# Output matmuls of causal attention issued two batches behind the scores, with six buffers for g

**Trace summary.** One profiled execution on the slowest core, in us unless ns is written; L12 is line 12 of the kernel. 1 busy time (PEld: TensorE's weight loads), 2 busy tenths in 40 slices (PEclk: granted clock), 3 DMA queues, 4 the chain that ended last, 5 costly groups with the idle time before them and its releaser, 6 DMA issues.

```text
span 1156.1 us, 24025 instructions; the slowest of 8 cores (1146.7 to 1156.1 us)
## 1 busy us (share of the span) xinstructions
PE 967.8 (84%) x8267; PEld 503.4 (44%) x8288; DVE 885.9 (77%) x929; ACT 782.2 (68%) x960; POOL 240.5 (21%) x189
## 2 busy tenths in 40 slices
PE   1578998999899999899989989987876587978777
PEld 1466554555455455455445545442222233433333
DVE  5595999899899999999999999998895343333422
ACT  2466788788788788878878878887771344353444
POOL 1002113312403501331240330143000303030300
PEclk9999999899899899999989989996568799999899
DMA  9760200200200020020020000009901000303011
GB/s 223 193 214 13 29 2 1 29 2 1 29 1 2 2 28 2 2 28 2 2 29 2 2 2 1 2 20 177 152 1 55 19 18 19 128 1 128 1 73 73
DMA packets 41556, 49.37 MB, mean 43 GB/s; under 512 B 26336, under 2 KB 31584, under 8 KB 41184
## 3 DMA queue, kind: packets, MB, share of 16 engines
q0 software_dynamic: 31760, 13.63, 10.2%
q1 hardware_dynamic: 9680, 34.20, 8.9%
HBM read 53.07 MB, written 8.39 MB: 53 GB/s over the span
## 4 chain that ended last, share of the span: by engine, by line
PE 62%; DVE 16%; issue 10%; ACT 7%; DMA 3%; POOL 1%; DVEq 0%; ACTq 0%; POOLq 0%
PE ps L284 37%; PE ps L285 22%; DVE pool_e L697 7%; ACT pool_e L547 4%; DMA pool_w<-W_attn 3%; DVE stats L651 2%; PE ps L323 1%; ACT pool_e L549 1%; ACT pool_e L578 1%; PE ps L440 1%; DVE pool_kt L634 1%; POOL msum L604 1%; DVE pool_e L662 1%; PE ps L358 1%; DVE pool_e L690 1%
## 5 line engine op out<-in xcount | busy, mean ns | idle before, releaser
L547 ACT ACTIVATE pool_e<-ps 128x1024 bf16<-128x1024 f32 x544 | 530.2, 1026 | 143.1 <-PE ps L285 120.7
L697 DVE SCALAR_TENSOR_TENSOR pool_e<-pool_e 128x1024 bf16<-128x1024 bf16 x512 | 610.6, 1240 | 17.8 <-ACT pool_e L547 10.2
L284 PE MATMUL ps<-pool_w,pool_l 128*128 128x256 bf16 (+1 forms) x2111 | 281.3, 284 | 20.7 <-DMA pool_w<-W_attn 14.1
L604 POOL TENSOR_TENSOR msum<-msum 128x65 f32<-128x65 f32 x120 | 138.3, 1152 | 589.8 <-DVE msum L639 575.4
L285 PE MATMUL ps<-pool_e,pool_kv 128*64 128x512 bf16 (+3 forms) x1472 | 216.3, 357 | 53.3 <-DVE pool_e L697 42.7
L284 PEld LDWEIGHTS ps<-pool_w,pool_l 128*128 128x128 bf16 x2112 | 197.1, 100 | 99.7 <-issue 68.4
L285 PE MATMUL ps<-pool_q,pool_kt 64*128 64x512 bf16 (+3 forms) x1472 | 191.2, 350 | 18.7 <-ACT pool_e L547 9.0
L284 PE MATMUL ps<-pool_e,pool_l 128*128 128x512 bf16 x501 | 122.6, 390 | 33.5 <-ACT pool_e L578 25.5
L285 PEld LDWEIGHTS ps<-pool_e,pool_kv 128*64 128x64 bf16 x1472 | 75.1, 112 | 164.1 <-issue 159.8
L578 ACT ACTIVATE pool_e<-ps,b_sb 128x512 bf16<-128x512 f32 x128 | 83.8, 687 | 82.7 <-PE ps L284 82.5
L285 PEld LDWEIGHTS ps<-pool_q,pool_kt 64*128 64x128 bf16 x1472 | 58.5, 98 | 125.3 <-issue 121.2
(11 more groups left out here) (58 smaller groups left out, 667.6 us busy)
## 6 DMA issues: line engine op xcount, KB each, us to landing
pool_av<-x_nat SPq DMA_DIRECT2D x16, 1024.0 KB, 5.8
pool_kv<-x_nat SPq DMA_DIRECT2D x16, 512.0 KB, 5.7
pool_w<-W_attn POOLq DMA_DIRECT2D x24, 256.0 KB, 6.8
y<-pool_kt SPq DMA_DIRECT2D x8, 512.0 KB, 3.4
y<-pool_kv SPq DMA_DIRECT2D x8, 512.0 KB, 3.4
pool_l<-W_proj POOLq DMA_DIRECT2D x2, 1024.0 KB, 16.5
pool_l<-V POOLq DMA_DIRECT2D x2, 1024.0 KB, 30.4
pool_l<-U POOLq DMA_DIRECT2D x2, 1024.0 KB, 42.4
```

Of the source, the lines that this page charges most:

```text
L284: return tensor.matmul(o, l, r, skip_group_check=True, start=st, stop=sp)
L547: j = scalar.activation(eb[N % 4], S, AF.Relu)
L604: gpsimd.tensor_add(msum[:, j, :], msum[:, j, :], msum[:, j - 1, :]).then_inc(s_ms, 1)
L697: vector.scalar_tensor_tensor(g, e, G_LIN, e, ALU.add, ALU.mult).then_inc(s_g, 1)
```

**Timings so far.**

- median of 3 runs: 1156.13 us (1155.68 to 1157.13)
- the profiled execution: 1157.66 us
- its span on the slowest core: 1156.1 us (cores 1146.7 to 1156.1)
- busy over the span: TensorE 84%, VectorE 77%, ScalarE 68%, GpSimd 21%
- chain that ended last: TensorE 62%, VectorE 16%, issue 10%, ScalarE 7%

**Task.**

```python
def polymax(x):                       # X_INT = -100, Y_INT = 1, DIVISOR = 1000
    lin  = where((x >= -100) & (x <= 0), (1 / -100) * x + 1, 0)
    poly = where(x > 0, x ** 2 + 1, 0)
    return (poly + lin) / 1000

x = x + attn(layernorm(x))            # 16 heads of 64; 4 sequences of 4096 x 1024
#   att = polymax(where(causal, q @ k.T / 8, -inf)); y = (att @ v) @ W_proj
x = x + ffn(layernorm(x))             # gelu((x @ U1) @ V1 + b1) @ U2 @ V2 + b2
```

**Change tried.** The output matmuls of a step are issued two steps (one pass of the loop) later, four steps behind the scores. The buffers of g become six; the two new ones lie in a part of `pool_w` that is unused during attention. VectorE's wait for a free g buffer and its evacuation of a finished group move by two steps with it. The buffers of e stay four.

```diff
         gb = [view(pool_e, 8192 + 2048 * i, BF16, [128, 2, 512]) for i in range(4)]
+        gb += [view(pool_w, 2048 * i, BF16, [128, 2, 512]) for i in range(2)]
...
-                               gb[N % 4][:, h, o:o + n], s["first"], True, (0, h * 64))
+                               gb[N % 6][:, h, o:o + n], s["first"], True, (0, h * 64))
...
-            for N in range(0, NP * NS + 2, 2):
+            for N in range(0, NP * NS + 4, 2):
...
-                if N >= 2:
-                    attend(N - 2)
-                    attend(N - 1)
+                if N >= 4:
+                    attend(N - 4)
+                    attend(N - 3)
...
-            for N in range(NP * NS + 3):
+            for N in range(NP * NS + 5):
...
-                    if N >= 4:
-                        vector.wait_ge(s_av, N - 3)
-                    e, g = eb[N % 4], gb[N % 4]
+                    if N >= 6:
+                        vector.wait_ge(s_av, N - 5)
+                    e, g = eb[N % 4], gb[N % 6]
...
-                if N >= 3 and STEPS[(N - 3) % NS]["last"]:
-                    finish_group((N - 3) // NS * 4 + STEPS[(N - 3) % NS]["c"])
+                if N >= 5 and STEPS[(N - 5) % NS]["last"]:
+                    finish_group((N - 5) // NS * 4 + STEPS[(N - 5) % NS]["c"])
```

**Forecast.** The prediction took VectorE's own work as the floor of the attention stage, with TensorE's waits on the path. Savings of 23 us from 200 to 860 us plus 2 to 3 us earlier gave 1130 us, range 1115 to 1147 us.

**After the run.** Change in run time: -2.5%.

The changed kernel takes 1128.32 us (median of 4 runs, 1127.64 to 1128.63) against 1155.91 us: a ratio of 0.9752, 95% interval 0.9723 to 0.9781, 27.6 us less. The profiled execution took 1128.25 us, its slowest core 1126.7 us (cores 1120.0 to 1126.7). Medians are over all runs of a kernel, while ratios leave out runs in which the cores of one die had a lower clock and took longer. Lines of the kernel after stand one lower than before: L698 forms g, L691 to L695 are the diagonal operations, L548 and L550 the relus, L676 the evacuation of a finished group; `pool_w<-pool_e` is a g in one of the two new buffers.

What follows compares the result with a forecast made beforehand.

Steps and rivals of the forecast that it cites:

- Lockstep, not saturation: Attention stage: VectorE (94.12 and 93.53 us in 100) and TensorE (90.14 and 92.03) wait for each other, neither saturated.
- Where the idle time lay: VectorE, 200 to 700 us: idle 18.4 us ahead of diagonal steps because relus come late, 8.6 us ahead of ordinary steps.
- The queue of relus: Attention stage: VectorE's delays no longer hold up TensorE's next scores, so relus queue in the four buffers of e.
- The sum: Attention stage: 23 us saved from 200 to 860 us, 2 to 3 us before 200 us, giving 1130 us.
- The 97.5: VectorE in attention: expected to be busy about 97.5 us in 100, saving some 3.5 us in 100.
- The last pair: Last pair, without filler: VectorE at 54.59 of 60 us, clock 0.60, so a similar share saved.
- VectorE as the floor: Attention stage: VectorE's own work sets the floor, so at most about 6 us in 100 can go.
- The way to slower: Attention stage: busier TensorE granted clock 0.90 instead of 0.96, 2 us in 100 longer, about 1169 us; slower: chance 0.06.
- The cost foreseen: Filler in attention: its waits for VectorE's evacuation, 4.0 us, may grow as TensorE runs further ahead.

**Why the prediction was right.**

The main cause, shown: the output matmuls' wait for g held up the scores of the next steps, and so VectorE, the fullest engine, stood idle. With them issued two steps later VectorE's idle time in the attention stage of one core (first diagonal operation to last evacuation) fell from 44.8 to 21.5 us, and the stage from 758.3 to 733.4 us. With that order undone and the six buffers kept, the kernel took 1159.29 us, no faster than before (1.0011, 0.9988 to 1.0034).

**Lockstep, not saturation.** The prediction read VectorE at about 94 us in 100 and TensorE at about 91 as two engines that wait for each other. That was right: no arithmetic went, and VectorE rose to about 97 while TensorE's waits for g fell from 23.5 to 1.1 us (200 to 750 us).

**Where the idle time lay.** VectorE's idle time was expected to lie ahead of diagonal steps, because their relu comes late. There it fell from 18.4 to 7.2 us between 200 and 700 us, ahead of ordinary steps from 8.6 to 3.6 us. One thing was overlooked: 6.4 of the 18.4 us ended with an output matmul that freed a buffer of g, not with a relu. With six buffers and the old order that wait went, the waits for relus took its place, and nothing was gained. The Trainium skill, "Perfetto Trace Analysis", Optimization Strategy, advises to look for the gaps of the engine one optimizes for and for what it waits on. The trace agrees: most of VectorE's gaps ended with a relu that came late (12.0 of the 18.4 us), and the cure was in TensorE's queue.

**The queue of relus needs no more buffers.** The prediction let relus queue in the four buffers of e. Four were enough for the gain once the scores came early, and six in the old order took 1156.11 us (1.0002, 0.9992 to 1.0011), while TensorE's wait for g stayed (44.0 us between 100 and 870 us). Six in the new order were not run.

**The sum.** About 97.5 us in 100 were expected for VectorE, and 23 us from 200 to 860 us with 2 to 3 us ahead of that: 1130 us. Measured were 97.28 and 96.73 us in two stretches, 24.9 us in the stage of one core (29.7 us on the core that was slowest before), and 1128.32 us. The 97.5 was a guess below a ceiling of 100: no row gave it. The sum's parts came out less well than their total. The seven pairs with filler were expected to save 3.5 us in 100 and saved 18.3 of 666.4 us on core 2, 2.7 in 100. The last pair, which has no filler, was expected to gain about the same share and gained more: 91.9 us became 85.3 us, 7.2 in 100. The two errors partly cancel, and so far the closeness of the number is luck. After the change VectorE has no gap over 0.2 us in the last pair until 1 us before the end.

**VectorE as the floor.** The prediction took VectorE's own work for the floor. This holds only in part. With 22 us of VectorE's work left out of the changed kernel (the mask of the diagonal steps), the time fell by 13 us, not by 22: in the last pair 2.4 of 2.8 us came back, beside filler 12.5 of 19.4 us. With an estimated 27 us of TensorE's work left out (one of eight chunks of the filler), the stage fell by 4.5 us and VectorE's idle time not at all. So VectorE's work counts most, but beside filler part of what it gives back is lost to later scores and relus. The Trainium skill, "Perfetto Trace Analysis", Identifying the Most-Contended Engine, takes occupancy as a fair measure for VectorE but not matmul busy time for TensorE. The two runs agree: TensorE looked 91% busy, and cutting its work by some 27 us was worth only 4.5 us.

**The way to slower.** A fuller TensorE was feared to be granted less clock. The clock went the other way, from 0.96 to 0.98 between 200 and 300 us and from 0.97 to 1.00 between 600 and 700 us. It follows from the order: with the old order put back it was 0.934 to 0.941 over the span, against 0.963 to 0.967 with the change. But it isn't the cause of the gain. At the same clock of 0.98 the pairs with filler took 667.2 us in the old order and 650.3 us with the output matmuls one step later; at 0.74 the last pair took 91.9 us before and 85.7 us with them one step later. Why the clock rose stays open: TensorE is about as busy as before, and waits about as long, but for relus and evacuations instead of g.

**The cost foreseen.** The filler's waits for VectorE's evacuation grew from 4.0 to 17.9 us (200 to 750 us), as expected, and cost little, since VectorE stayed at about 97 us in 100.

**What to carry to other kernels.**

When two engines are over 90% busy and neither is full, look at which wait in the in-order queue of one holds up the work that feeds the other; moving the consumer later in that queue cost two buffers here. Here one extra step of slack, about one VectorE operation (1.24 us) and about as long as the longest wait (1.3 us), gave 84% of the gain, the second the rest; more buffers without the new order gave nothing. Then test the floor by taking a known amount of work from each engine in turn: the share of it that the time gives back tells which one bounds, and how close the next one lies.

**What the runs showed of the hardware.**

The first diagonal operation of a pair became slower when it started earlier in a GpSimd operation. VectorE and GpSimd on core 2 before and after (start us, us, engine, line):

```profile
395.60 3.43 POOL L609 TENSOR_SCALAR msnap<-msum 128x1024 bf16<-128x1024 f32 x1 [0.29 <-POOL msum L604]
397.00 0.84 DVE L690 TENSOR_TENSOR pool_e<-pool_e 128x1024 bf16<-128x1024 bf16 x1 [0.60 <-ACT pool_e L549]
```

```profile
387.91 3.42 POOL L610 TENSOR_SCALAR msnap<-msum 128x1024 bf16<-128x1024 f32 x1 [0.28 <-POOL msum L605]
388.63 1.52 DVE L691 TENSOR_TENSOR pool_e<-pool_e 128x1024 bf16<-128x1024 bf16 x1
390.26 0.69 DVE L693 TENSOR_TENSOR pool_e<-pool_e 128x1024 bf16<-128x1024 bf16 x1
```

The same operation takes 0.69 us elsewhere. At this place it took 0.84 us in six of the eight pairs before, when it started later within GpSimd's operation, and takes 1.52 us in seven of eight after; its mean rose from 732 to 896 ns between 200 and 700 us (925 ns where g lies in a new buffer). The Trainium skill, "GPSIMD Engine Reference", Specifications, says that GpSimd shares its SBUF interfaces with VectorE and contends with some of VectorE's instructions, those with two SBUF inputs among them. The trace agrees in part: the first operation is stretched, but the second has two SBUF inputs too, runs within the same 3.42 us, and takes 0.69 us. The first ends 1.19 us before GpSimd's operation does in all 48 cases read (eight pairs on cores 0, 2 and 6, before and after), although it starts anywhere from 0.23 to 1.64 us into it. So the two operations are tied to each other up to that point, and the second diagonal operation starts behind it. What ties them isn't shown. The change made it 0.7 us a pair dearer.
